# Top-k attention stage: head sums on ScalarE, a later reciprocal on VectorE, and another order of the steps

## The chip, the cores and the metric

One core of one Trainium2 chip runs the whole program. The metric is device time in microseconds. The kernel before took 1450.26 us (median of three runs, 1448.52 to 1450.58).

## What is computed

The program is four layers of gated cross-attention and feed-forward on x (64 sequences of 64 tokens, 128 channels) with a context of 64 rows of 96 channels for each sequence. The change lies in the second attention layer. Cut to what matters:

```
Q = (x_text @ Wq).reshape(Bb, Tt, H, DH)            # H = 4 heads, DH = 32
K = (x_vision @ Wk).reshape(Bb, Gg, H, DH)
scores = jnp.einsum('bthd,bghd->bhtg', Q, K) / np.sqrt(DH)
topv, topi = jax.lax.top_k(scores, K_TOP)           # 32 of 64
probs = jax.nn.softmax(topv, axis=-1)
attn = jnp.zeros_like(scores).at[bi, hi, ti, topi].set(probs)
attn_mean = attn.mean(axis=1)
V = x_vision @ Wv
c_t = jnp.einsum('btg,bgd->btd', attn_mean, V) * text_mask[..., None]
scale_in, shift_in = jnp.split(c_t @ W_film_in + b_film_in, 2, axis=-1)
scale_out, shift_out = jnp.split(c_t @ W_film_out + b_film_out, 2, axis=-1)
```

Behind it come a convolution over the sequence, a feed-forward block and a norm. They are the same on both sides of the change.

## The kernel before

The 4096 tokens are 32 tiles of 128 (two sequences each). The function `attention_ssm` writes, for each engine, a list of steps, one for each tile; the engines run their lists in the order written and meet through semaphores only. Tile t has the buffer `s = t % 2`, and the tile before has `o`. So a step of an engine holds pieces of several tiles: where `pe_step(t)` says `pe_scores(e, t + 1, o)`, it makes the scores of the next tile.

For one tile the work is:

- GpSimd (`norm`, L1534) normalizes x into `k.xn`, ScalarE keeps a copy of it as `U` (`act_keep_u`), and TensorE turns it (`pe_turn`). ScalarE copies the result to `k.xnT`.
- TensorE makes queries and keys (`pe_query`, `pe_keys`). ScalarE copies the keys four times, each time scaled with a column of `head_of` that leaves one head, so that `kbd` has a block for each head; the scores are then two products with 256 columns (`pe_scores`, L1967). ScalarE copies them to `W` (L1859) and GpSimd adds the mask (`mask_scores`).
- VectorE takes the 32 largest of 64 for each head in four rounds (`topk_round`): MAX8 (L1703) finds eight, MATCH_REPLACE8 (L1709) marks them in `W2`. After half of the first round GpSimd negates the maximum (`negate_max`), and ScalarE takes the exponentials of the row (L1879).
- VectorE sets to zero what was not taken (L1744), sums each head (L1750) and takes the reciprocal (L1752). ScalarE multiplies the reciprocal with the text mask (L1848) and scales the four heads (L1851).
- TensorE adds the heads up and turns them (`pe_attn`, L1975), ScalarE copies the result (L1892), TensorE multiplies it with the values (`pe_context`, L1983), ScalarE copies that (L1896), and TensorE makes the FiLM terms: a product that adds the bias row (`pe_film_bias`, L1988), then the product itself (`pe_film`, L1992), both of 512 columns. ScalarE copies them out (L1902, L1903), and GpSimd modulates (`modulate`).

In the first 13 steps GpSimd also gathers the rows of the feed-forward layer ahead (`route.pool_pair`), and VectorE adds them to x (`route.dve_pair`). After the last tile VectorE runs `k.perturb`, the preparation of the next layer's weights, while TensorE convolves; then VectorE copies the convolution out (L1770).

Of the kernel before, what the change touches and what calls it, by code (L numbers as in the profile page):

```python
# [1406 lines left out]
def attention_ssm(k, io, freed, route):  # L1407
# [23 lines left out]
    head_of = cv.f32(H)  # L1431
# [10 lines left out]
    kbd = cv.f32(2, 2, H, CTX)  # L1442
# [3 lines left out]
    m8 = cv.f32(4, H, 8)  # L1446
    nm, sums, rec = cv.f32(2, H), cv.f32(2, H), cv.f32(2, H)
# [19 lines left out]
    e_done, sel_done, n_step, a_done = sem("exp"), sem("selected"), sem("norm_step", 2 * TILES), sem("attn")  # L1467
# [58 lines left out]
    def rstd(e, t, s):  # L1526

        two, rs = k.veps[:, 0, 2 * s:2 * s + 2], k.rstd[:, 0, 2 * s:2 * s + 2]
        e.wait_ge(ln_mv_done.sem, ln_mv_done.at(t + 1))
        nc.gpsimd.tensor_tensor(two, k.mv[:, 0, s, 1:2].to_broadcast([P, 2]), k.eps2[:], ALU.add).then_inc(ln_ve_done.sem, 1)  # L1530
        e.wait_ge(ln_ve_done.sem, ln_ve_done.at(t + 1))
        nc.gpsimd.tensor_tensor(rs, two, k.half[:, 0:2], ALU.pow).then_inc(ln_rstd_done.sem, 1)

    def norm(e, t, s):  # L1534

        e.wait_ge(ln_rstd_done.sem, ln_rstd_done.at(t + 1))
        if not (isinstance(t, int) and t < 2):
            e.wait_ge(xt_full.sem, xt_full.at(t - 1))
            e.wait_ge(u_kept.sem, u_kept.at(t - 1))
        e.nop(nofuse=True)  # L1540
        nc.gpsimd.tensor_scalar(k.xn[:, s, 0, :], k.x[:, t, :], k.mv[:, 0, s, 0:1], k.rstd[:, 0, 2 * s:2 * s + 1],
                                ALU.subtract, ALU.mult).then_inc(ln_out_done.sem, 1)
        nc.gpsimd.tensor_scalar(XS[:, t, :], k.x[:, t, :], k.mv[:, 0, s, 0:1], k.rstd[:, 0, 2 * s + 1:2 * s + 2],
# [22 lines left out]
    def pool_step(e, t, s):  # L1566

        o = 1 - s
        negate_max(e, t, s)
        if more(t, 1):  # L1570
            mask_scores(e, t + 1, o)
        if more(t, 3):
            norm(e, t + 3, o)
        if more(t, 2):
            e.wait_ge(v_full.sem, v_full.at(t + 1))
            e.nop(nofuse=True)
            ctx_copy(t + 2, s)
        if isinstance(t, int) and t < route.PAIRS:
# [15 lines left out]
    def pool(e):  # L1594
# [5 lines left out]
        for t in range(4):  # L1600
            rstd(e, t, t % 2)
            if t < 3:
                norm(e, t, t % 2)
# [24 lines left out]
        e.wait_ge(u_kept.sem, u_kept.at(TILES))  # L1628
# [3 lines left out]
        e.wait_ge(ln_out_done.sem, ln_out_done.at(TILES))  # L1632
# [21 lines left out]
    def dve_prep(e):  # L1654
# [37 lines left out]
    def topk_round(e, t, s, r):  # L1692
# [29 lines left out]
    def dve_step(e, t, s):  # L1722
# [7 lines left out]
        topk_round(e, t, s, 0)  # L1730
        if isinstance(t, int) and 2 <= t < 16:
# [1580 lines left out]
```

## Time and profile before

| | |
|---|---|
| runs | 1450.26 us median (1448.52 to 1450.58) |
| profiled execution: time, span | 1442.74 us, 1441.0 us |
| busy share of the span | PE 90%, DVE 75%, ACT 63%, POOL 48% |
| granted TensorE clock, mean | 0.967 of full speed |

In the profile PE is TensorE's products and PEld its weight loads, DVE is VectorE, ACT is ScalarE, POOL is GpSimd. Full speed of the TensorE clock is 2.4 GHz; 0.5 is 1.2 GHz. L1859 is line 1859 of the kernel before. The stage of the change runs from about 464 to 686 us of the span.

### The profile page before, as it was taken

The numbers are of one execution on the slowest core, as the hardware profiler recorded it, in microseconds if no ns is written. First come the engines' busy times: TensorE is split into PE (matmuls) and PEld (weight loads), VectorE is DVE, ScalarE is ACT, GpSimd is POOL, SyncE is SP. The second block draws the span as 40 slices with busy tenths as digits, with TensorE's granted clock in tenths as the row PEclk, the third lists the DMA queues.
The fourth block names the chain that finished last, engine by engine and source line by source line (L and its number), as shares of the span: only waits on it lengthen the run. The fifth ranks groups of instructions, "written<-read, shape, count | busy, mean of one in ns | idle before, by whom it ended". The sixth has DMA issues, their size and how long they took to land.

```text
span 1441.0 us, 48806 instructions
## 1 busy us (share of the span) xinstructions
PE 1302.8 (90%) x17517; PEld 1002.8 (70%) x17517; DVE 1073.8 (75%) x4453; ACT 900.9 (63%) x1997; POOL 692.7 (48%) x1233
## 2 busy tenths in 40 slices
PE   6999999999866888888788899989999999999997
PEld 5788888888645444444555667677777777788885
DVE  5887888887452999999989544358899998766664
ACT  5666666566435877887133455545888898756553
POOL 3655555567463988664576221123334333433330
PEclk9999999999878999999999999989999999999999
DMA  8050000000443002600200100000000000000000
GB/s 197 3 131 0 0 0 1 3 26 15 127 148 112 20 19 70 132 0 1 68 4 1 39 0 0 0 1 2 3 1 0 1 3 3 2 10 7 7 16 23
DMA packets 67151, 43.14 MB, mean 30 GB/s; under 512 B 24746, under 2 KB 63492, under 8 KB 66884
## 3 DMA queue, kind: packets, MB, share of 16 engines
q1 hardware_dynamic: 58628, 33.97, 9.5%
q0 software_dynamic: 2048, 4.20, 0.9%
q10 hardware_dynamic: 6336, 3.15, 0.7%
q8 instruction: 84, 1.38, 0.4%
q14 instruction: 55, 0.45, 0.1%
HBM read 28.71 MB, written 12.58 MB: 29 GB/s over the span
## 4 chain that ended last, share of the span: by engine, by line
PE 36%; DVE 21%; ACT 7%; issue 6%; POOL 1%; SPq 1%; DMA 1%; DVEq 0%; ACTq 0%; POOLq 0%
DVE arena L1709 5%; PE ps L2332 4%; PE ps L2680 4%; DVE arena L1703 4%; PE ps L2323 4%; PE ps L2687 3%; PE ps L2761 3%; PE ps L2674 2%; PE ps L2741 2%; PE ps L2730 2%; PE ps L2749 2%; PE ps L2833 2%; DVE xn L682 1%; PE ps L2802 1%; ACT arena L2904 1%
## 5 line engine op out<-in xcount | busy, mean ns | idle before, releaser
L3193 POOL TENSOR_TENSOR arena<-arena 128x512 f32<-128x512 f32 x64 | 67.8, 1060 | 110.9 <-DVE arena L3115 110.9
L1709 DVE MATCH_REPLACE8 arena<-arena 128x64 f32<-128x64 f32 x512 | 101.8, 209 | 0.5 <-issue 0.2
L2185 DVE TENSOR_SCALAR_CACHE_REDUCE thr_hits<-thr_abs,thr_candidate 128x512 bf16<-128x512 f32 (+1 forms) x248 | 101.7, 475 | 0.0
L2680 PE MATMUL ps<-arena,toeplitz 96*128 96x128 f32 x512 | 72.2, 285 | 8.8 <-ACT arena L2914 6.0
L2332 PEld LDWEIGHTS ps<-arena,toeplitz 128*128 128x128 f32 x512 | 63.4, 192 | 21.8 <-issue 12.2
L1703 DVE MAX8 arena<-arena 128x8 f32<-128x64 f32 x512 | 76.1, 212 | 2.7 <-issue 1.9
L2405 ACT ACTIVATE toeplitz<-ps,arena 128x512 f32<-128x512 f32 x64 | 42.3, 685 | 56.8 <-PE ps L2323 56.7
L620 POOL TENSOR_TENSOR arena<-arena 128x1024 f32<-128x1024 f32 x32 | 61.4, 1919 | 31.0 <-DVE arena L561 31.0
L542 DVE TENSOR_REDUCE arena<-ps 128x16 f32<-128x1024 f32 x32 | 39.1, 1222 | 49.3 <-PE ps L361 49.2
L2680 PEld LDWEIGHTS ps<-arena,toeplitz 96*128 96x128 f32 x512 | 63.9, 196 | 14.4 <-issue 8.4
L390 PEld LDWEIGHTS ps<-arena 128*64 128x64 f32 x1024 | 60.3, 139 | 19.2 <-issue 11.0
L3167 POOL TENSOR_TENSOR ln_veps<-ln_mv,eps 128x1 f32<-128x1 f32 x64 | 12.2, 190 | 127.9 <-DVE ln_mv L2953 127.9
L2674 PE MATMUL ps<-xnT,toeplitz 128*128 128x128 f32 x512 | 69.8, 280 | 1.2 <-ACT xnT L2848 1.2
L2761 PE MATMUL ps<-arena 128*64 128x128 f32 x1024 | 67.8, 273 | 3.1 <-ACT arena L2860 3.1
L2687 PE MATMUL ps<-toeplitz,arena 96*64 96x256 f32 x512 | 70.3, 396 | 0.0
L2761 PEld LDWEIGHTS ps<-arena 128*64 128x64 f32 x1024 | 59.9, 136 | 14.8 <-ACT arena L2860 7.0
L2332 PE MATMUL ps<-arena,toeplitz 128*128 128x128 f32 x512 | 67.6, 277 | 1.0 <-ACT toeplitz L2405 1.0
L3089 DVE TENSOR_REDUCE arena<-ps 128x8 f32<-128x512 f32 x64 | 43.8, 685 | 32.8 <-PE ps L2749 32.6
L674 POOL TENSOR_TENSOR ln_veps<-ln_mv,eps 128x4 f32<-128x4 f32 x24 | 5.3, 220 | 128.0 <-DVE ln_mv L668 128.0
L341 PE MATMUL ps<-arena 96*128 96x128 f32 x512 | 65.2, 281 | 0.0
L390 PE MATMUL ps<-arena 128*64 128x128 f32 x1024 | 64.1, 277 | 1.2 <-ACT arena L461 1.2
L2674 PEld LDWEIGHTS ps<-xnT,toeplitz 128*128 128x128 f32 x512 | 63.8, 196 | 1.7 <-ACT xnT L2848 1.5
(472 smaller groups left out, 4108.0 us busy)
## 6 DMA issues: line engine op xcount, KB each, us to landing
toeplitz<-ssm_toeplitz_scratch SPq DMA_DIRECT2D x2, 2048.0 KB, 17.7
arena<-L_ffn_packed SPq DMA_DIRECT2D x24, 128.5 KB, 3.3
toeplitz<-L_ffn_packed SPq DMA_DIRECT2D x24, 128.5 KB, 2.2
f_rows<-arena SPq DMA_DIRECT2D x2, 1536.0 KB, 9.5
f_outs<-arena ACTq DMA_DIRECT2D x12, 256.0 KB, 2.5
ssm_toeplitz_scratch<-ssm_padded_kernel SPq DMA_DIRECT2D x1, 2048.0 KB, 11.5
out<-x_res SPq DMA_DIRECT2D x8, 256.0 KB, 2.3
arena<-ctx SPq DMA_DIRECT2D x2, 768.0 KB, 6.0
```

What stands on the lines that cost most here:

```text
L341: last = nc.tensor.matmul(ps[:, c // 4, c % 4 * P:(c % 4 + 1) * P], w_k[0:DC, c * P:(c + 1) * P], cg[0:DC, s, :], start=True, stop=True)
L390: last = nc.tensor.matmul(ps[64 * b:64 * b + 64, 2, 0:D], OT[:, b, c, :], w_o[:, b, c, :], start=(c == 0), stop=(c == C - 1))
L620: nc.gpsimd.tensor_tensor(PR_heads, PR_heads, rc.unsqueeze(2).to_broadcast([P, HEADS, CTX]), ALU.mult).then_inc(s_prob.sem, 1)
L1703: ins = V.max(m8[:, r, h, :], src[:, s, h, :])
L1709: ins = V.match_replace(W2[:, s, h, :], m8[:, r, h, :], src[:, s, h, :], TAKEN)
L2185: ins = V.tensor_scalar(self.hits[:, j, at:at + n], self.abs[:, at:at + n], self.cand[:, c:c + 1].bitcast(F32), 0.0, ALU.is_ge, ALU.add, a ...
L2332: last = nc.tensor.matmul(ps[:, 3 + x % 2, j * P:(j + 1) * P], hT[:, u % 3, j * P:(j + 1) * P], w2[:, x, c, :], start=(c == 0 and j == 0), ...
L2674: last = T_.matmul(ps[:, 1, c * P:(c + 1) * P], weights[phase].q[:, c * P:(c + 1) * P], xnT[:, s * P:(s + 1) * P], start=True, stop=True)
L2680: last = T_.matmul(ps[:, 0, c * P:(c + 1) * P], weights[phase].k[0:DC, c * P:(c + 1) * P], cg[0:DC, s, :], start=True, stop=True)
L2687: last = T_.matmul(ps[64 * m:64 * m + 64, 5, 256 * b:256 * b + 256], cg[0:DC, s, b * CTX:(b + 1) * CTX], by_parity[0:DC, m, :, :], start=T ...
L2761: last = T_.matmul(ps[64 * m:64 * m + 64, 0, 0:D], OT[:, m, c, :], w_o[:, m, c, :], start=(c == 0), stop=(c == C - 1))
L3193: G_.tensor_tensor(probs, probs, rc[:, s, :].unsqueeze(2).to_broadcast([P, heads, CTX]), ALU.mult).then_inc(s_prob.sem, 1)
```

## The change

The sum of each head is taken by ScalarE from the 32 values that the four rounds found: `m8` now keeps them per head, and `act_sums` takes their exponentials with a sum as a second output. VectorE no longer sums; its reciprocal of tile t - 1 stands behind the first round of tile t. GpSimd multiplies it with the mask. ScalarE's order is new: sums first, exponentials of tile t ahead of the scaling of tile t - 1, FiLM copies two tiles behind. GpSimd normalizes straight into `U`. The keys are copied once, and the scores are eight products of 32 rows, one for each head and sequence, with their results in the free columns of banks 0 to 3, so that the scores wait until those banks' copies are made. The bias product is made twice; the second starts the sum again. Line numbers behind the change differ by up to some 30.

```diff
-    kbd = cv.f32(2, 2, H, CTX)
+    kT = cv.f32(2, P)
-    m8 = cv.f32(4, H, 8)
+    m8 = cv.f32(2, H, 4, 8)
...
+    def mask_inverse(e, t, s):
+        e.wait_ge(rec_done.sem, rec_done.at(t + 1))
+        nc.gpsimd.tensor_scalar(rec[:, s, :], rec[:, s, :], tmask[:, t:t + 1], None, ALU.mult).then_inc(r_done.sem, 1)
...
     def pool_step(e, t, s):
         o = 1 - s
+        if more(t, 3):
+            add_eps(e, t + 3, o)
         negate_max(e, t, s)
+        if more(t, 3):
+            deviations(e, t + 3, o)
+        if t > 0:
+            mask_inverse(e, t - 1, o)
         if more(t, 1):
             mask_scores(e, t + 1, o)
...
-        if more(t, 4):
-            rstd(e, t + 4, s)
-        if not (isinstance(t, int) and t == 0):
-            modulate(e, t - 1, o)
+        if t > 1:
+            modulate(e, t - 2, s)
...
     def dve_step(e, t, s):
...
         topk_round(e, t, s, 0)
+        if not (isinstance(t, int) and t == 0):
+            inverse_sums(e, t - 1, o)
...
-        head_sums(e, t, s)
-
-    def head_sums(e, t, s):
-        V = nc.vector
-        e.wait_ge(sel_done.sem, sel_done.at(t + 1))
-        V.tensor_reduce(sums[:, s, :], EX[:, s, :, :], AX.X, ALU.add).then_inc(n_step.sem, 1)
-        e.wait_ge(n_step.sem, n_step.at(2 * t + 1))
-        V.reciprocal(rec[:, s, :], sums[:, s, :]).then_inc(n_step.sem, 1)
+
+    def inverse_sums(e, t, s):
+        e.wait_ge(sum_done.sem, sum_done.at(t + 1))
+        e.nop(nofuse=True)
+        nc.vector.reciprocal(rec[:, s, :], sums[:, s, :]).then_inc(rec_done.sem, 1)
...
     def act_keys(e, t, s):
         e.wait_ge(k_full.sem, k_full.at(t + 1))
-        for h in range(H):
-            last = nc.scalar.activation(kbd[:, s, :, h, :], ps[:, 2, 0:P].rearrange("p (b j) -> p b j", b=2), ACT.Copy,
-                                        scale=head_of[:, h:h + 1])
-        last.then_inc(k_laid.sem, 1)
+        nc.scalar.copy(kT[:, s, :], ps[:, 2, 0:P]).then_inc(k_laid.sem, 1)
...
+    def act_sums(e, t, s):
+        e.wait_ge(tk.sem, tk.at(16 * t + 16))
+        if not (isinstance(t, int) and t < 2):
+            e.wait_ge(rec_done.sem, rec_done.at(t - 1))
+        for h in range(H):
+            found = m8[:, s, h, :, :].rearrange("p r n -> p (r n)")
+            last = nc.scalar.activation(found, found, ACT.Exp,
+                                        bias=nm[:, s, h:h + 1], scale=SCALE, accum_out=sums[:, s, h:h + 1])
+        last.then_inc(sum_done.sem, 1)
...
     def act_step(e, t, s):
         o = 1 - s
-        film = not (isinstance(t, int) and t == 0)
+        chosen = not (isinstance(t, int) and t == 0)
+        if chosen:
+            act_sums(e, t - 1, o)
+        if more(t, 2):
+            e.wait_ge(xt_full.sem, xt_full.at(t + 3))
+            nc.scalar.copy(k.xnT[:, s, 0:P], ps[:, 0, 0:P]).then_inc(xt_laid.sem, 1)
+            act_keys(e, t + 2, s)
+        if not (isinstance(t, int) and t < 2):
+            act_film(e, t - 2, s)
         if more(t, 1):
             act_scores(e, t + 1, o)
         e.wait_ge(v_full.sem, v_full.at(t + 1))
         nc.scalar.copy(vs[0:CTX, s, :, :].rearrange("p b d -> p (b d)"), ps[0:CTX, 4, 0:2 * D]).then_inc(v_laid.sem, 1)
-        if film:
-            act_scale(e, t - 1, o)
         if more(t, 2):
-            e.wait_ge(xt_full.sem, xt_full.at(t + 3))
-            nc.scalar.copy(k.xnT[:, s, 0:P], ps[:, 0, 0:P]).then_inc(xt_laid.sem, 1)
-            act_keys(e, t + 2, s)
-        if film:
-            act_turned(e, t - 1, o)
+            act_query(e, t + 2, s)
         e.wait_ge(nm_done.sem, nm_done.at(t + 1))
         for h in range(H):
             last = nc.scalar.activation(EX[:, s, h, :], W[:, s, h, :], ACT.Exp, bias=nm[:, s, h:h + 1], scale=SCALE)
         last.then_inc(e_done.sem, 1)
-        if film:
+        if chosen:
+            act_scale(e, t - 1, o)
+        if chosen:
+            act_turned(e, t - 1, o)
+        if chosen:
             act_context(e, t - 1, o)
-        if more(t, 2):
-            act_query(e, t + 2, s)
-        if more(t, 3):
-            act_keep_u(e, t + 3, o)
-        if film:
-            act_film(e, t - 1, o)
...
     def pe_query(e, t, s):
...
+        if not (isinstance(t, int) and t < 2):
+            e.wait_ge(s_laid.sem, s_laid.at(t))
     def pe_scores(e, t, s):
...
+        if more(t, 1):
+            e.wait_ge(xt_laid.sem, xt_laid.at(t + 2))
+            e.wait_ge(k_laid.sem, k_laid.at(t + 2))
         for b in range(2):
-            last = T.matmul(ps[64 * b:64 * b + 64, 3, 0:H * CTX], qT[:, s, 64 * b:64 * b + 64], flat(kbd[:, s, b, :, :]), start=True, stop=True)
+            toks = slice(64 * b, 64 * b + 64)
+            for h in range(H):
+                rows = slice(DH * h, DH * h + DH)
+                last = T.matmul(ps[toks, h, SC:SC + CTX], qT[rows, s, toks], kT[rows, s, toks], start=True, stop=True)
     def pe_film_bias(e, t):
         e.wait_ge(f_laid.sem, f_laid.at(t))
+        for n in range(1):
+            T.matmul(ps[:, 7, :], first_row, wfraw, start=True, stop=True)
         T.matmul(ps[:, 7, :], first_row, wfraw, start=True, stop=False)
```

**ScalarE, one step late in the tile loop.** Lines before: L1848 and L1851 mask and scale, L1873 is xnT, L1831 the keys, L1892 the turned attention, L1879 the exponentials, L1896 the context, L1837 the query, L1843 keeps `U`, L1902 is the first FiLM copy. Before:

```order
L1848 ACTIVATE arena<-arena 128x4
L1851 ACTIVATE arena<-arena 128x64 x4
L1873 COPY xnT<-ps 128x128
L1831 ACTIVATE arena<-ps,arena 128x2x64 x4
L1892 COPY arena<-ps 64x128
L1879 ACTIVATE arena<-arena 128x64 x4
L1896 COPY arena<-ps 128x128
L1837 COPY arena<-ps 128x128
L1843 COPY arena<-xn 128x128
L1902 COPY arena<-ps 128x256
```

And now, with L1848 the sums, L1876 xnT, L1835 the keys, L1909 and L1910 FiLM, L1866 the scores, L1883 the values, L1839 the query, L1888 the exponentials, L1858 the scaling, L1899 the turned attention and L1903 the context:

```order
L1848 ACTIVATE arena<-arena 128x32 x4
L1876 COPY xnT<-ps 128x128
L1835 COPY arena<-ps 128x128
L1909 COPY arena<-ps 128x256
L1910 COPY arena<-ps 128x256
L1866 COPY arena<-ps 128x256
L1883 COPY arena<-ps 64x256
L1839 COPY arena<-ps 128x128
L1888 ACTIVATE arena<-arena 128x64 x4
L1858 ACTIVATE arena<-arena 128x64 x4
L1899 COPY arena<-ps 64x128
L1903 COPY arena<-ps 128x128
```

xnT and keys stood between scaling and turned copy, and the exponentials between turned and context copy; now scaling, turned copy and context copy follow one another, and the sums, xnT and the keys open the next step.

**TensorE, the same step.** L1967 the scores, L2004 the values, L1949 the turn of xn, L1954 the keys, L1988 the bias, L1975 the turn of the attention, L1983 the context, L1959 the query, L1992 FiLM. Before:

```order
L1967 MATMUL ps<-arena 64x256 x2
L2004 MATMUL ps<-arena 64x128 x2
L1949 MATMUL ps<-ident,xn 128x128
L1954 MATMUL ps<-ctxT,arena 128x128
L1988 MATMUL ps<-arena,ssm_cross_product 128x512
L1975 MATMUL ps<-ident,arena 64x128 x4
L1983 MATMUL ps<-arena 128x64 x2
L1959 MATMUL ps<-xnT,arena 128x128
L1992 MATMUL ps<-arena 128x512
```

And now, with L1959 the turn of `U`, L1964 the keys, L2013 FiLM, L1986 the scores, L2030 the values, L1972 the query, L2008 and L2009 the bias, L1994 the turn of the attention and L2002 the context:

```order
L1959 MATMUL ps<-ident,arena 128x128
L1964 MATMUL ps<-ctxT,arena 128x128
L2013 MATMUL ps<-arena 128x512
L1986 MATMUL ps<-arena 64x64 x8
L2030 MATMUL ps<-arena 64x128 x2
L1972 MATMUL ps<-xnT,arena 128x128
L2008 MATMUL ps<-arena,ssm_cross_product 128x512
L2009 MATMUL ps<-arena,ssm_cross_product 128x512
L1994 MATMUL ps<-ident,arena 64x128 x4
L2002 MATMUL ps<-arena 128x64 x2
```

The query moved from behind the context product to ahead of the bias, the scores from two products to eight, and the FiLM product to the next step.

**VectorE, the start of a tile.** Before, with L1744 the selection, L1750 the head sum and L1752 the reciprocal of the tile that ends:

```order
L1744 SCALAR_TENSOR_TENSOR arena<-arena 128x256
L1750 TENSOR_REDUCE arena<-arena 128x4
L1752 RECIPROCAL arena<-arena 128x4
L1703 MAX arena<-arena 128x8 x4
L1709 MATCH_REPLACE arena<-arena 128x64 x4
L1715 BN_STATS ln_stat<-x_res 128x6
```

And now, with the first round in L1708 and L1714:

```order
L1708 MAX arena<-arena 128x8 x4
L1714 MATCH_REPLACE arena<-arena 128x64 x4
L1756 RECIPROCAL arena<-arena 128x4
L1720 BN_STATS ln_stat<-x_res 128x6
L1708 MAX arena<-arena 128x8 x4
```

The head sum is gone, and the reciprocal of the tile before stands behind the first round.

## Rows read from the trace of the kernel before

**Rows 1.** Windows: us, busy time and instructions of each engine, clock, DMA, GB/s
```profile
464.00:575.00 111.00, 88.11 (x437) 50.34 (x436) 107.60 (x858) 88.69 (x338) 97.83 (x165) 0.95 0.13 35
575.00:645.00 70.00, 60.52 (x294) 33.84 (x293) 67.14 (x542) 57.49 (x224) 46.18 (x91) 0.95 0.33 68
...
598.60:602.00 3.40, 2.15 (x15) 1.68 (x15) 3.40 (x34) 3.33 (x16) 2.74 (x5) 1.00 0.24 19
602.10:605.50 3.40, 3.40 (x10) 1.44 (x10) 2.92 (x21) 1.37 (x5) 1.45 (x4) 0.51 0.00 0
```

**Rows 2.** Chain of waits, 580 to 686 us, shares by line
```profile
by line: DVE arena L1709 24.4%; DVE arena L1703 20.5%; issue 14.2%; PE ps L1975 5.1%; DVE arena L1744 4.9%; DVE arena L1750 4.9%; ACT arena L1851 4.7%; PE ps L1992 4.3%; PE ps L1983 2.4%; PE ps L1959 1.6%; PE ps L1967 1.5%; PE ps L2004 1.2%
```

**Rows 3.** Timeline of VectorE: start us, us, engine, line, operation, out<-in, count
```profile
610.84 0.42 DVE L1750 TENSOR_REDUCE arena<-arena 128x4 f32<-128x256 f32 x1
611.29 0.18 DVE L1752 RECIPROCAL arena<-arena 128x4 f32<-128x4 f32 x1
...
617.46 0.42 DVE L1750 TENSOR_REDUCE arena<-arena 128x4 f32<-128x256 f32 x1
```

**Rows 4.** Timeline of ScalarE, one step
```profile
612.04 0.37 ACT L1859 COPY arena<-ps 128x256 f32<-128x256 f32 x1
...
612.58 0.30 ACT L1848 ACTIVATE arena<-arena 128x4 f32<-128x4 f32 x1
612.91 1.06 ACT L1851 ACTIVATE arena<-arena 128x64 f32<-128x64 f32 x4
613.88 0.24 ACT L1873 COPY xnT<-ps 128x128 f32<-128x128 f32 x1
614.03 1.14 ACT L1831 ACTIVATE arena<-ps,arena 128x128 f32<-128x128 f32 x4
615.15 0.26 ACT L1892 COPY arena<-ps 64x128 f32<-64x128 f32 x1
615.31 1.06 ACT L1879 ACTIVATE arena<-arena 128x64 f32<-128x64 f32 x4
616.28 0.25 ACT L1896 COPY arena<-ps 128x128 f32<-128x128 f32 x1
616.59 0.27 ACT L1837 COPY arena<-ps 128x128 f32<-128x128 f32 x1
616.82 0.30 ACT L1843 COPY arena<-xn 128x128 f32 x1
...
618.50 0.37 ACT L1859 COPY arena<-ps 128x256 f32<-128x256 f32 x1
```

**Rows 5.** Timeline of TensorE, the same step
```profile
612.59 1.02 PE L1988 MATMUL ps<-arena,ssm_cross_product 128*128 128x512 f32 x2
614.03 1.09 PE L1975 MATMUL ps<-ident,arena 128*64 128x128 f32 x8 [0.41 <-ACT arena L1851]
...
616.07 0.49 PE L1959 MATMUL ps<-xnT,arena 128*128 128x128 f32 x2
```

**Rows 6.** Timeline of TensorE, scores of the first attention layer
```profile
300.84 1.16 PE L361 MATMUL ps<-arena 64*64 64x64 f32 x64
```

**Rows 7.** Timeline of ScalarE, the last tile
```profile
686.31 1.07 ACT L1851 ACTIVATE arena<-arena 128x64 f32<-128x64 f32 x4
688.55 0.26 ACT L1892 COPY arena<-ps 64x128 f32<-64x128 f32 x1 [1.18 <-PE ps L1975]
689.57 0.27 ACT L1896 COPY arena<-ps 128x128 f32<-128x128 f32 x1 [0.76 <-PE ps L1983]
```

**Rows 8.** Timeline of GpSimd, the same line in two steps with gathers
```profile
485.30 0.24 POOL L1559 TENSOR_SCALAR arena<-arena 128x4 f32<-128x4 f32 x1
...
492.66 0.25 POOL L1559 TENSOR_SCALAR arena<-arena 128x4 f32<-128x4 f32 x1
```

**Rows 9.** Timeline of VectorE: end of tile 0's rounds, last reciprocal, first convolution copy
```profile
468.51 0.22 DVE L1709 MATCH_REPLACE8 arena<-arena 128x64 f32<-128x64 f32 x1
...
685.30 0.18 DVE L1752 RECIPROCAL arena<-arena 128x4 f32<-128x4 f32 x1
...
712.91 4.27 DVE L1770 COPY arena<-ps 128x512 f32<-128x512 f32 x7
```

More of the change, by code:

```diff
@@ L1445, in attention_ssm @@
     EX = cv.f32(2, H, CTX)
-    m8 = cv.f32(4, H, 8)
-    nm, sums, rec = cv.f32(2, H), cv.f32(2, H), cv.f32(2, H)
+    m8 = cv.f32(2, H, 4, 8)
+    nm, rec = cv.f32(2, H), cv.f32(2, H)
+    sums, raw, inv = cv.f32(2, H), cv.f32(2, 2), cv.f32(2, 2)
     vs = cv.f32(2, 2, D)
@@ L1524, in ctx_copy, with add_eps, deviations @@
         nc.gpsimd.tensor_copy(cg[:, s, :], k.ctxT[:, bass.ts(t, P)]).then_inc(c_laid.sem, 1)
[L1526 to L1528 removed]
+    def add_eps(e, t, s):
         e.wait_ge(ln_mv_done.sem, ln_mv_done.at(t + 1))
[L1530 removed]
+        nc.gpsimd.tensor_tensor(raw[:, s, :], k.mv[:, 0, s, 1:2].to_broadcast([P, 2]), k.eps2[:], ALU.add).then_inc(ln_ve_done.sem, 1)
+    def deviations(e, t, s):
         e.wait_ge(ln_ve_done.sem, ln_ve_done.at(t + 1))
[L1532 removed]
+        nc.gpsimd.tensor_tensor(inv[:, s, :], raw[:, s, :], k.half[:, 0:2], ALU.pow).then_inc(inv_done.sem, 1)
+    def mask_inverse(e, t, s):
+        e.wait_ge(rec_done.sem, rec_done.at(t + 1))
+        nc.gpsimd.tensor_scalar(rec[:, s, :], rec[:, s, :], tmask[:, t:t + 1], None, ALU.mult).then_inc(r_done.sem, 1)
     def norm(e, t, s):
[L1536 to L1541, printed above, removed]
+        e.wait_ge(inv_done.sem, inv_done.at(t + 1))
+        nc.gpsimd.tensor_scalar(U[:, t, :], k.x[:, t, :], k.mv[:, 0, s, 0:1], inv[:, s, 0:1],
                                 ALU.subtract, ALU.mult).then_inc(ln_out_done.sem, 1)
[L1543 removed]
+        nc.gpsimd.tensor_scalar(XS[:, t, :], k.x[:, t, :], k.mv[:, 0, s, 0:1], inv[:, s, 1:2],
                                 ALU.subtract, ALU.mult).then_inc(b_out.sem, 1)
@@ L1599, in pool @@
             ctx_copy(t, t)
[L1600 to L1603, printed above, removed]
+        for t in range(3):
+            add_eps(e, t, t % 2)
+            deviations(e, t, t % 2)
+            norm(e, t, t % 2)
         mask_scores(e, 0, 0)
@@ L1701, in topk_round @@
                 e.nop(nofuse=True)
+            if r == 0 and half == 0 and not (isinstance(t, int) and t < 2):
+                e.wait_ge(sum_done.sem, sum_done.at(t - 1))
+                e.nop(nofuse=True)
             for h in (2 * half, 2 * half + 1):
-                ins = V.max(m8[:, r, h, :], src[:, s, h, :])
+                ins = V.max(m8[:, s, h, r, :], src[:, s, h, :])
             ins.then_inc(tk.sem, 1)
@@ L1944, in attention_ssm @@
     T = nc.tensor
+    SC = 384
     def pe_turn(e, t, s):
@@ L1958, in pe_query @@
         e.wait_ge(q_laid.sem, q_laid.at(t))
+        if not (isinstance(t, int) and t < 2):
+            e.wait_ge(s_laid.sem, s_laid.at(t))
+            e.nop(nofuse=True)
         T.matmul(ps[:, 1, 0:P], wq, k.xnT[:, s, 0:P], start=True, stop=True).then_inc(q_full.sem, 1)
@@ L1996, in pe_step @@
         o = 1 - s
-        film = not (isinstance(t, int) and t == 0)
+        chosen = not (isinstance(t, int) and t == 0)
+        if more(t, 2):
+            pe_turn(e, t + 2, s)
+            pe_keys(e, t + 2, s)
+        if not (isinstance(t, int) and t < 2):
+            pe_film(e, t - 2, s)
         if more(t, 1):
@@ L2012, in pe_step @@
             pe_context(e, t - 1, o)
-        if more(t, 2):
-            pe_query(e, t + 2, s)
-        if film:
-            pe_film(e, t - 1, o)
     def pe_mask(e):
@@ L2039, in pe @@
     def pe(e):
-        pipelined_tiles(e, lambda t, s: pe_step(e, t, s), tail=4)
-        pe_film_bias(e, TILES - 1)
+        for t in range(TILES):
+            pe_step(e, t, t % 2)
+        pe_film(e, TILES - 2, 0)
         pe_attn(e, TILES - 1, 1)
         pe_context(e, TILES - 1, 1)
+        pe_film_bias(e, TILES - 1)
         pe_film(e, TILES - 1, 1)
```

51 lines of the change are left out of this document (22 added, 29 removed).

## The prediction

> **What bounds the kernel now.** I read the windows first, to see who is full in the top-k stage (464 to 686 us), then the chain of waits there, then the timelines of VectorE, ScalarE and TensorE over one tile. The windows [rows 1] show VectorE busy 107.6 of 111 us and then 67.1 of 70: it has next to no idle time. The chain of waits of the second half [rows 2] is mostly VectorE's two top-k lines, L1709 with 24.4% and L1703 with 20.5%, but ScalarE's scaling (L1851) and TensorE's products (L1975, L1992, L1983) stand in it too. So a second engine is close. The timelines say which: one tile takes VectorE 617.46 - 610.84 = 6.62 us, from one head sum to the next [rows 3], and takes ScalarE 618.50 - 612.04 = 6.46 us from one score copy to the next [rows 4]. The reader should see that ScalarE's round has hardly a hole. While TensorE turns the attention tile (1.09 us) [rows 5], ScalarE lays the next tile's xnT and four key copies, 613.88 to 615.15; while TensorE makes the context product, ScalarE does the exponentials, 615.31 to 616.28 [rows 4]. Its order of work hides TensorE's answers.
>
> **What the change takes from VectorE.** The head sum L1750 goes: 611.29 - 610.84 = 0.45 us per tile [rows 3]. The reciprocal is no longer behind a sum that has just been written, which I price at 0.1 us less, between nothing and its whole 0.18. VectorE's round would be 6.62 - 0.55 = 6.1 us, if nothing made it wait.
>
> **What it does to GpSimd.** It gains one small multiplication per tile, 0.24 us like L1559 [rows 8]. In the first tiles, where it issues the gathers, its round is now 492.66 - 485.30 = 7.36 us [rows 8], and would be 7.6.
>
> **What it does to ScalarE: the term that decides.** An engine works in its order. The new order puts scaling, turned copy and context copy directly behind one another at the end of a step, with nothing between them, and starts the next step with the sums, then xnT, keys, scores, query. Each of scores and query is also one trip to TensorE and back. I add the round up from the sums of one tile to the sums of the next:
>
> 1. Four exponentials over 32 columns with a sum. An instruction over 4 columns takes 0.30 us, and four over 64 hold the engine 616.28 - 615.31 = 0.97 us [rows 4]; halving the columns saves little, so 0.9. What the sum output costs is not in the trace. Below: nothing. Above: each is like one more instruction, another 0.97. A gain is excluded, since no instruction goes. I take 0.4, nearer to nothing, since no second pass over the data is asked for. Together 1.3 us.
> 2. xnT copy to keys copy 614.03 - 613.88 = 0.15, and one key copy, which is now a copy like the query's, 0.27 [rows 4]: 0.42 us.
> 3. TensorE's 32-row scores, for which ScalarE waits: 0.06 from ScalarE's end to TensorE's start (612.91 + 1.06 = 613.97 [rows 4] to 614.03 [rows 5]) and 0.03 back (614.03 + 1.09 = 615.12 to 615.15 [rows 4, 5]). The product itself: 64 records of 64x64 took 1.16 us [rows 6], so 16 records take about 0.45. Upper end: the eight products run one after the other like the eight records of 1.09 us [rows 5], 1.1. Lower end: 0.29, a quarter of the 1.16. I take 0.45, since different heads use different rows as in [rows 6]. Together 0.55 us. The FiLM copies, moved here, lie in this wait.
> 4. Score copy 0.37 us [rows 4].
> 5. Query: the product now waits for the score copy; 0.06 + 0.49 + 0.03 [rows 5] = 0.58 us. The value copy lies in this wait.
> 6. Query copy, which holds the engine 616.82 - 616.59 = 0.23 us [rows 4].
> 7. Exponentials 0.97 us.
> 8. Scaling, turn, turned copy, context product, context copy, with nothing between them. The last tile of the kernel before runs exactly this: from 686.31 to 689.57 + 0.27 = 689.84 [rows 7], 3.53 us.
>
> The sum is 7.95 us. 2.7 us of that are TensorE's, and its clock is at half for a tenth of this stage (granted 0.95 [rows 1]); a tenth of 2.7 would be 0.27, of which some falls into covered work. I take 0.15: **8.1 us per tile**, against 6.1 for VectorE and 7.6 for GpSimd. ScalarE becomes the bound.
>
> TensorE agrees: the second bias product is another 1.02 us [rows 5]. It lies between query product and attention turn, where TensorE has 0.23 + 0.97 + 1.07 + 0.15 = 2.4 us until the scaling is done, and both bias products need 2.04. I cost it at nothing; without that cover it would be 1 us per tile. The FiLM product, another one of 512 columns, lies behind the context copy beside items 1 and 2 (1.7 us).
>
> Waits added on VectorE: its reciprocal waits for the sums of the tile before, and the three later rounds of top-k queue behind it. Even with nothing overlapped, 6.1 + 1.3 + 0.1 = 7.5 is below 8.1, so it idles some 2 us per tile and delays nobody. What frees VectorE and GpSimd is thus worth nothing.
>
> *A rule weighed.* [rows 6] gives 16 records 0.45 us. The Trainium skill, "TensorEngine Tiling (Array Packing)", Key Properties, says that different tiles of the array compute in parallel, but that a change of the tiling mode drains TensorE. By its count, eight tiles of 32x64 against four of 64x64, the scores would take half as long, an estimate that gives 31 x 0.23 = 7 us less; by its drains they would cost more. No row here shows a 32-row product.
>
> *A second rule.* TensorE was busy 2.15 of 3.40 us before the granted clock fell to 0.51 [rows 1]. The Trainium skill, "TensorE: Matmul & The Clock Gate", Part 1, says that sustained activity holds the clock at 2.4 GHz. By that the doubled product would remove the 0.15, 31 x 0.15 = 4.7 us less; the trace speaks half against it, since the clock falls although TensorE is busy 60.5 of 70 us [rows 1].
>
> **The sum.** The first sums can start when VectorE has finished tile 0's rounds, 468.51 + 0.22 = 468.7 us [rows 9]. Steps 1 to 29 are full: 29 x 8.1 = 234.9. Step 30 lacks xnT, keys and query but waits for the FiLM product: 7.1. Step 31 lacks the scores too: 6.5. The last sums start at 717.2, and the last reciprocal ends 1.3 + 0.2 later, at 718.7; before it ended at 685.30 + 0.18 = 685.5 [rows 9]. **+33 us.** Behind it VectorE's weight perturbation follows as before, until the copies at 712.91 [rows 9]; the tail of TensorE grows by the bias product, now ahead of the last FiLM product, but VectorE is the later one there. On the profiled execution's 1442.74 us this gives 1476; its own median was 7.5 us above that execution, 1450.26, so the median forecast is **1483.5 us**. Lower ends (sum output free, scores 0.29, no clock loss) give 7.4 per tile, 1462; upper ends (0.97, 1.1 and 0.27) give 9.4, 1524. The likely part of this is 1465 to 1505.
>
> **The rivals.**
> - *Cheaper on the bound (faster).* If VectorE alone sets the pace, 18 tiles behind the gathers gain 0.5 us each, 9 us: 1441; with the first 13 too, 1434. For it: VectorE is full today [rows 1]. Against it: it holds only if ScalarE's round stays below 6.1, so if 2 us of my eight items were covered; items 7 and 8 alone are 4.5. Chance 0.07.
> - *No change.* ScalarE's round comes to 6.9, today's mean: 1450. Chance 0.03.
> - *GpSimd sets the first half.* ScalarE's round is about 6.6, and GpSimd's 7.6 binds over 13 tiles against some 7.1 now: 1456. Chance 0.05.
> - *Dear sums or scores.* The sum output costs a whole instruction slot, or the eight score products run in series: 9.2 per tile, 34 us more than the forecast: 1517. For it: neither operation is in the trace. Chance 0.13.
> - *The forecast:* 0.72.
>
> **How the numbers follow.** About 0.2%, 3 us, can be told from no change here. Faster 0.07, same 0.03, slower 0.90. The range leaves out the first two rivals (0.10) and some of the last: 1456 to 1516.
>
> **What would show it.** In the changed profile: from one L1848 group (the sums) to the next 8.1 us on ScalarE; idle time of ScalarE before the turned copy near 1.2 us and before the context copy near 0.8, as [rows 7] have it; VectorE idle some 2 us per tile, ended by ScalarE ahead of the reciprocal L1756; the chain of waits in ScalarE and TensorE with hardly any top-k line. Wrong if VectorE stays full with 6.1 us per tile; the size is wrong where the sums hold ScalarE other than 1.3 us or the scores TensorE other than 0.45.

## The result, and the profile after

The changed kernel takes 1483.18 us (median of four runs, 1481.51 to 1485.17) against 1449.39 us for the kernel before on the same chip (1447.29 to 1450.58): a ratio of 1.027, 95% interval 1.0243 to 1.0297, slower. The forecast was 1483.5. The profiled execution took 1485.17 us with a span of 1483.4; its own excess over the profiled execution of before is 42.4 us, of which 33.8 are the medians' and the rest lies in where the two executions stand to their medians (2.0 above, 6.6 below).

Windows of the changed kernel, in the same columns as [rows 1]; the loop now runs from about 470 to 733 us:

```profile
476.00:575.00 99.00, 75.18 (x507) 42.99 (x507) 79.41 (x651) 65.69 (x296) 81.08 (x140) 0.98 0.06 17
575.00:645.00 70.00, 52.89 (x363) 30.13 (x369) 51.57 (x434) 47.00 (x214) 42.09 (x87) 1.00 0.47 101
```

No engine is full any more. VectorE fell from 67.1 to 51.6 of 70 us, TensorE from 60.5 to 52.9. When everybody has holes, the bound is a chain that passes between engines, and the chain of waits from 580 to 717 us says which:

```profile
by line: issue 14.1%; PE ps L1994 13.5%; ACT arena L1888 13.2%; ACT arena L1858 11.9%; PE ps L2002 7.5%; ACT arena L1848 6.9%; PE ps L2013 6.4%; PE ps L1972 5.6%; PE ps L1986 5.1%; ACT arena L1866 3.9%; PE ps L1959 3.0%; PE ps L1964 2.6%; A
```

The two top-k lines that headed [rows 2] are not among these; ScalarE's lines and the TensorE products it waits for are. ScalarE is not full either (47.0 of 70 us): its round is its work and its waits together. VectorE, in the groups of the loop (476 to 731 us; count, busy time, mean ns, idle time ahead and what ended it):

```profile
L1756 DVE RECIPROCAL arena<-arena 128x4 f32<-128x4 f32 x31 | 5.5, 178 | 54.0 <-ACT arena L1848 54.0
```

54.0 us over 31 tiles, 1.74 each, stand ahead of the reciprocal, ended by ScalarE's sums. One step of ScalarE (start, us, engine, line, operation, idle time ahead):

```profile
618.17 0.32 ACT L1848 ACTIVATE arena<-arena 128x32 f32<-128x32 f32 x1
618.40 0.19 ACT L1848 ACTIVATION_READ_ACCUMULATOR arena<-arena 128x1 f32 x1
618.49 0.30 ACT L1848 ACTIVATE arena<-arena 128x32 f32<-128x32 f32 x1
...
619.40 0.24 ACT L1876 COPY xnT<-ps 128x128 f32<-128x128 f32 x1
619.55 0.26 ACT L1835 COPY arena<-ps 128x128 f32<-128x128 f32 x1
...
620.69 0.37 ACT L1866 COPY arena<-ps 128x256 f32<-128x256 f32 x1 [0.34 <-DVE arena L1708]
621.05 0.37 ACT L1883 COPY arena<-ps 64x256 f32<-64x256 f32 x1
621.85 0.27 ACT L1839 COPY arena<-ps 128x128 f32<-128x128 f32 x1 [0.43 <-PE ps L1972]
622.01 1.06 ACT L1888 ACTIVATE arena<-arena 128x64 f32<-128x64 f32 x4
622.98 1.05 ACT L1858 ACTIVATE arena<-arena 128x64 f32<-128x64 f32 x4
625.21 0.26 ACT L1899 COPY arena<-ps 64x128 f32<-64x128 f32 x1 [1.18 <-PE ps L1994]
626.23 0.27 ACT L1903 COPY arena<-ps 128x128 f32<-128x128 f32 x1 [0.76 <-PE ps L2002]
626.40 0.32 ACT L1848 ACTIVATE arena<-arena 128x32 f32<-128x32 f32 x1
...
634.40 0.27 ACT L1903 COPY arena<-ps 128x128 f32<-128x128 f32 x1 [0.76 <-PE ps L2002]
634.82 0.32 ACT L1848 ACTIVATE arena<-arena 128x32 f32<-128x32 f32 x1
```

ACTIVATION_READ_ACCUMULATOR is the instruction that reads out the sum. From sums to sums: 626.40 - 618.17 = 8.23 us, then 634.82 - 626.40 = 8.42. The waits of 1.18 and 0.76 us ahead of turned and context copy are those of [rows 7], now in every tile instead of in the last one alone. The wait put down to L1708 ahead of the score copy is not VectorE's: what that copy needs of the top-k was done a tile earlier, and the thing that comes last is the score product. TensorE in the same step:

```profile
617.81 0.39 PE L1964 MATMUL ps<-ctxT,arena 128*128 128x128 f32 x2
618.07 1.12 PE L2013 MATMUL ps<-arena 128*128 128x512 f32 x2
620.05 0.38 PE L1986 MATMUL ps<-arena 32*64 32x64 f32 x16 [0.86 <-ACT arena L1835]
620.36 0.65 PE L2030 MATMUL ps<-arena 128*64 128x128 f32 x4
621.35 0.46 PE L1972 MATMUL ps<-xnT,arena 128*128 128x128 f32 x2 [0.34 <-ACT arena L1866]
621.65 1.02 PE L2008 MATMUL ps<-arena,ssm_cross_product 128*128 128x512 f32 x2
622.51 1.02 PE L2009 MATMUL ps<-arena,ssm_cross_product 128*128 128x512 f32 x2
624.08 1.09 PE L1994 MATMUL ps<-ident,arena 128*64 128x128 f32 x8 [0.55 <-ACT arena L1858]
```

TensorE waits for ScalarE ahead of scores, query and turn, and ScalarE for TensorE behind each of them and again for the context: in each of these trips one of the two works while the other stands. Both bias products end 0.55 us before the turn may start, so they are covered, as forecast.

The 42.4 us between the two profiled executions lie in three places. *Entry, +6.8:* VectorE's first MAX8 of the loop starts at 470.00 us instead of 463.23. *The loop, +40.3:* from there to the start of the last reciprocal 262.4 us instead of 222.1. *Behind it, -4.7:* 751.0 us to the end of the span instead of 755.7.

### The profile page after: what moved, and what is told of

It is laid out like the page before. It is cut to its first block, busy times and chain, and to the rows that moved or that the text cites. A ratio compares the mean times of both kernels' runs of the same rounds, so it can differ in the third digit from the quotient of the medians.

```text
span 1483.4 us, 49589 instructions
## 1 busy us (share of the span) xinstructions
PE 1324.7 (89%) x17933; PEld 1017.0 (69%) x17965; DVE 1060.4 (71%) x4416; ACT 897.3 (60%) x2093; POOL 701.0 (47%) x1265
## 4 chain that ended last, share of the span: by engine, by line
PE 42%; ACT 13%; DVE 8%; issue 7%; SPq 1%; POOL 1%; DMA 0%; ACTq 0%; DVEq 0%; another core or an unknown queue 0%; POOLq 0%
PE ps L2355 4%; PE ps L2703 4%; PE ps L2346 4%; PE ps L2710 3%; PE ps L2784 3%; PE ps L1994 2%; ACT arena L1888 2%; PE ps L2697 2%; ACT arena L1858 2%; PE ps L2753 2%; PE ps L2764 2%; PE ps L2856 2%; PE ps L2772 2%; PE ps L2013 2%; PE ps L2002 1%
## 5 line engine op out<-in xcount | busy, mean ns | idle before, releaser
L1714 DVE MATCH_REPLACE8 arena<-arena 128x64 f32<-128x64 f32 x512 | 102.1, 211 | 0.5 <-issue 0.2
L1708 DVE MAX8 arena<-arena 128x8 f32<-128x64 f32 x512 | 76.4, 213 | 2.3 <-issue 1.5
L390 PEld LDWEIGHTS ps<-arena 128*64 128x64 f32 x1024 | 60.3, 140 | 19.2 <-issue 10.9
L348 PE MATMUL ps<-xnT,arena 128*128 128x128 f32 x512 | 62.6, 275 | 1.6 <-DVE x_res L533 0.6
```

Source lines behind the costliest of these rows:

```text
L348: last = nc.tensor.matmul(ps[:, 2 + c // 4, c % 4 * P:(c % 4 + 1) * P], w_q[:, c * P:(c + 1) * P], k.xnT[:, s, 0:P], start=True, stop=True)
L390: last = nc.tensor.matmul(ps[64 * b:64 * b + 64, 2, 0:D], OT[:, b, c, :], w_o[:, b, c, :], start=(c == 0), stop=(c == C - 1))
L1708: ins = V.max(m8[:, s, h, r, :], src[:, s, h, :])
L1714: ins = V.match_replace(W2[:, s, h, :], m8[:, s, h, r, :], src[:, s, h, :], TAKEN)
```

## The experiments

Theory: ScalarE's in-order round, in which each trip to TensorE stands uncovered, is the bound, and it is the order that uncovers them. Rivals: VectorE's new wait for the sums; GpSimd; the second bias product; the sums' own price. Rounds, in us, run from one selection on VectorE (L1744 before, L1751 after) to the next, and are means over tiles 1 to 13, the first half, and 15 to 29, the second half, in the profile (before 7.22 / 6.77, after 8.37 / 8.31). Ratios are to the kernel before on the same chip.

**1. One bias product.**

```diff
-        for n in range(1):
-            T.matmul(ps[:, 7, :], first_row, wfraw, start=True, stop=True)
```

> The changed kernel with the bias product made once. Theory (ScalarE's round of about 8.3 us is a sum of work and uncovered trips to TensorE; the bias product lies beside the exponentials and the scaling): the time stays within 0.4% of the changed kernel's 1483 us, and a round stays at 8.2 to 8.4 us. Rival (the second bias product lies on the path): 31 rounds lose about 0.85 us each, 1457 us. If TensorE's clock falls more often without the product, 3 to 8 us more than 1483.

1487.29 us, ratio 1.0313 (1.0277 to 1.0349); rounds 8.62 / 8.50. Taking work from TensorE made no round shorter: the product is not on the path. From 575 to 700 us TensorE's wait ahead of the turn grew from 0.55 to 1.41 us per tile, and ScalarE's behind it stayed (1.18 and 1.17). The rounds even grew (8.2 to 8.4 expected). Windows of this run, of the loop and of one piece of it:

```profile
575.00:645.00 70.00, 46.81 (x330) 27.14 (x330) 51.90 (x437) 46.21 (x207) 40.91 (x84) 0.95 0.45 99
...
617.00:620.80 3.80, 2.00 (x11) 1.00 (x10) 3.77 (x33) 2.40 (x10) 3.44 (x9) 1.00 0.01 2
620.95:624.30 3.35, 3.35 (x25) 1.73 (x23) 1.13 (x10) 1.95 (x12) 0.56 (x2) 0.50 0.00 0
```

TensorE was busy 2.00 of 3.80 us, and the granted clock then fell to its lower level; the clock was at that level for 41.0 us of this loop, and for 10.9 us (at its start) with two products. The loop is 268.5 us against 262.4. Where the clock stays up the rounds are the same: the five from tile 3 on take 8.55, 8.08, 8.58, 8.12 and 8.43 us with one product, and 8.55, 8.09, 8.57, 8.14 and 8.42 with two. The round of tile 14, in which the clock falls, and the one behind it take 8.46 and 9.13 against 8.18 and 8.64. So in this order the second product pays for itself through the clock, by some 6 us in these two profiles; the intervals of the two ratios overlap, so the times alone don't show it.

**2. Scaling ahead of the exponentials**, with two bias products and with one:

```diff
+        if chosen:
+            act_scale(e, t - 1, o)
         e.wait_ge(nm_done.sem, nm_done.at(t + 1))
         for h in range(H):
             last = nc.scalar.activation(EX[:, s, h, :], W[:, s, h, :], ACT.Exp, bias=nm[:, s, h:h + 1], scale=SCALE)
         last.then_inc(e_done.sem, 1)
         if chosen:
-            act_scale(e, t - 1, o)
```

> The changed kernel with ScalarE's scaling of tile t - 1 ahead of the exponentials of tile t, as before the change; the bias product stays doubled. Theory: the exponentials (0.97 us) now cover ScalarE's wait for the turned attention (1.18 us), but both bias products (1.9 us behind the query) end about 0.5 us after the scaling and hold the turn: a round of about 7.85 us, 15 us less, 1468 us (1460 to 1476). Rival (VectorE's wait for the sums sets the time): no difference, 1483 us.

> Scaling ahead of the exponentials as in e2_scale_first, and the bias product made once. Theory: the exponentials' whole 0.97 us is covered, a round of about 7.4 us, 30 us less than the changed kernel: 1453 us (1447 to 1462). Rival (VectorE's wait for the sums sets the time): 1483 us.

Two products: 1464.84 us, ratio 1.0138 (1.0115 to 1.0162), rounds 7.82 / 7.70. One: 1455.16 us, 1.0082 (1.0053 to 1.0111), rounds 7.72 / 7.34. Exchanging two neighbours on ScalarE gives back half of the loss, because the turn of the attention now runs while ScalarE does 0.97 us of exponentials. TensorE and ScalarE with two products:

```profile
623.79 1.02 PE L2009 MATMUL ps<-arena,ssm_cross_product 128*128 128x512 f32 x2
624.74 1.09 PE L1994 MATMUL ps<-ident,arena 128*64 128x128 f32 x8
```

```profile
624.26 1.05 ACT L1890 ACTIVATE arena<-arena 128x64 f32<-128x64 f32 x4
625.87 0.26 ACT L1899 COPY arena<-ps 64x128 f32<-64x128 f32 x1 [0.55 <-PE ps L1994]
```

The wait ahead of the turned copy is 0.55 us instead of 1.18, and the turn starts right behind the second bias product; with one product the wait is 0.22 us per tile (3.7 us over 17 tiles, 575 to 700 us). So now the second bias product costs 0.36 us per tile in the second half (0.10 in the first): its cover was the wait that went.

**3. The reciprocal behind the third round of top-k** instead of the first, which gives the sums two more rounds of VectorE's time:

```diff
         topk_round(e, t, s, 0)
-        if not (isinstance(t, int) and t == 0):
-            inverse_sums(e, t - 1, o)
...
         topk_round(e, t, s, 2)
+        if not (isinstance(t, int) and t == 0):
+            inverse_sums(e, t - 1, o)
```

> The changed kernel with VectorE's reciprocal behind the third round of top-k in place of the first, so that two more rounds can run before VectorE waits for ScalarE's sums. Theory (VectorE only waits for ScalarE): within 0.5% of 1483 us, and VectorE's idle time moves to another wait without getting less. Rival (the reciprocal's wait holds up the rounds queued behind it and sets the time): about 2 us per tile less, 1425 us.

1486.74 us, ratio 1.0305 (1.0275 to 1.0335), rounds 8.30 / 8.32. The loop takes 262.4 us, as in the changed kernel. VectorE's selection (467 to 723 us):

```profile
L1751 DVE SCALAR_TENSOR_TENSOR arena<-arena 128x256 f32<-128x256 f32 x32 | 13.6, 426 | 49.5 <-ACT arena L1888 49.1
```

The largest idle time on the page, VectorE's 54.0 us ahead of the reciprocal, has gone from there (1.5 us are left behind ScalarE's sums) and stands ahead of the selection, ended by ScalarE's exponentials, without any effect on the loop: it is a consequence, not the cause.

**4. Every part of the change but the second bias product, in an order that covers the trips.** Cut to ScalarE's part; TensorE's list and two of its waits (the turn of xn waits for the scores of tile t instead of t - 1, the scores no longer for the next tile's keys) follow from it.

```diff
         if chosen:
             act_sums(e, t - 1, o)
-        if more(t, 2):
-            e.wait_ge(xt_full.sem, xt_full.at(t + 3))
-            nc.scalar.copy(k.xnT[:, s, 0:P], ps[:, 0, 0:P]).then_inc(xt_laid.sem, 1)
-            act_keys(e, t + 2, s)
-        if not (isinstance(t, int) and t < 2):
-            act_film(e, t - 2, s)
...
+        if not (isinstance(t, int) and t < 2):
+            act_film(e, t - 2, s)
+        if chosen:
+            act_scale(e, t - 1, o)
         if more(t, 2):
-            act_query(e, t + 2, s)
+            e.wait_ge(xt_full.sem, xt_full.at(t + 3))
+            nc.scalar.copy(k.xnT[:, s, 0:P], ps[:, 0, 0:P]).then_inc(xt_laid.sem, 1)
+            act_keys(e, t + 2, s)
...
-        if chosen:
-            act_scale(e, t - 1, o)
         if chosen:
             act_turned(e, t - 1, o)
+        if more(t, 2):
+            act_query(e, t + 2, s)
         if chosen:
             act_context(e, t - 1, o)
```

> All parts of the change (sums on ScalarE, the later reciprocal, the mask on GpSimd, 32-row scores, one key copy) with one bias product, and an order in which every trip to TensorE has work beside it: sums, scores, values, FiLM, scaling, xnT, keys, exponentials, turned copy, query, context; on TensorE scores, values, FiLM, turn, keys, bias, attention, query, context. Theory (the order costs, not the parts): ScalarE's round falls to about 6.3 us; GpSimd's 7.6 us bind in the 13 tiles with gathers; the loop takes about 214 to 225 us, so within 0.7% of the kernel before. Rival (the parts themselves cost, the sums and the wait of the reciprocal): a round stays above 7.2 us, over 1% slower than before.

1439.22 us (1435.1 to 1439.97), ratio 0.9948 (0.9927 to 0.9968): 0.5% below the kernel before, clear of the interval. Rounds 7.58 / 6.11. ScalarE, one round of it:

```profile
618.28 0.32 ACT L1848 ACTIVATE arena<-arena 128x32 f32<-128x32 f32 x1
...
620.86 1.06 ACT L1858 ACTIVATE arena<-arena 128x64 f32<-128x64 f32 x4 [0.19 <-POOL arena L1537]
621.83 0.24 ACT L1884 COPY xnT<-ps 128x128 f32<-128x128 f32 x1
621.98 0.26 ACT L1835 COPY arena<-ps 128x128 f32<-128x128 f32 x1
622.14 1.07 ACT L1888 ACTIVATE arena<-arena 128x64 f32<-128x64 f32 x4
623.11 0.26 ACT L1899 COPY arena<-ps 64x128 f32<-64x128 f32 x1
623.52 0.27 ACT L1839 COPY arena<-ps 128x128 f32<-128x128 f32 x1 [0.16 <-PE ps L1972]
624.13 0.27 ACT L1903 COPY arena<-ps 128x128 f32<-128x128 f32 x1 [0.34 <-PE ps L2002]
624.47 0.32 ACT L1848 ACTIVATE arena<-arena 128x32 f32<-128x32 f32 x1
```

The turned copy has no wait left, the score copy none; what remains is 0.19 us for GpSimd ahead of the scaling, and 0.16 and 0.34 us for TensorE. The same instructions, the sums among them, fit into 6.19 us. In the first half 7.58 is GpSimd's, with the mask multiplication and the gathers, the 7.6 of the prediction: from 490 to 560 us it waits for another engine once, for 0.7 us, and otherwise stands only between its own issues. There the change does cost, 0.36 us per tile, which the second half more than returns. The windows of this run from 464 to 560 and from 580 to 660 us:

```profile
464.00:560.00 96.00, 77.35 (x509) 45.53 (x509) 85.30 (x698) 68.43 (x306) 85.56 (x147) 0.88 0.08 21
580.00:660.00 80.00, 74.51 (x535) 43.27 (x535) 77.69 (x679) 70.47 (x327) 61.72 (x132) 1.00 0.30 62
```

In the second half VectorE is busy 77.7 of 80 us, full again, with the 6.1 us per tile that the prediction gave it, and TensorE 74.5.

**5. The sums back on VectorE**, in the changed order (a tensor_reduce behind the selection, no act_sums):

```diff
+        e.wait_ge(sel_done.sem, sel_done.at(t + 1))
+        V.tensor_reduce(sums[:, s, :], EX[:, s, :, :], AX.X, ALU.add).then_inc(sum_done.sem, 1)
...
-        if chosen:
-            act_sums(e, t - 1, o)
```

> The changed kernel with the head sums back on VectorE behind the selection (0.45 us more there) and without ScalarE's four sums. Theory: ScalarE's round loses 1.23 us of work, but its wait for the scores then lasts until TensorE has made the FiLM product behind the context copy (1.5 us from the context copy), so only 0.5 to 0.7 us per tile come back: a round of 7.6 to 7.8 us, 15 to 22 us less than the changed kernel. Rival (the round is a plain sum of ScalarE's work): 1.23 us per tile, 38 us less.

1462.42 us, ratio 1.0105 (1.0072 to 1.0138), rounds 7.44 / 7.62. Of the sums' 1.23 us only 0.69 come back in the second half (8.31 - 7.62), and 0.93 in the first (8.37 - 7.44). ScalarE there:

```profile
618.13 0.27 ACT L1837 COPY arena<-ps 128x128 f32<-128x128 f32 x1
619.19 0.37 ACT L1909 COPY arena<-ps 128x256 f32<-128x256 f32 x1 [0.79 <-PE ps L2012]
```

The FiLM copies, which found their product ready behind the sums, now wait 0.79 us for it: the sums had been hiding a fourth trip.

**6. The covered order with two bias products.** The diff to experiment 4 is that of experiment 1, reversed.

> The covered order (e5_covered_order: every part of the change but the second bias product, with each trip of ScalarE's round lying beside other work) with the bias product issued twice again. In the change as made the second product cost nothing (e1_single_bias without it was no faster), and the theory says why: TensorE stood idle for ScalarE in every round. In e5_covered_order TensorE is nearly full in the second half, so there the same product should come onto the path: about 0.85 us more per tile for tiles 15 to 29 (6.11 to about 6.95), nothing in tiles 1 to 13, where GpSimd's round of 7.58 sets the pace; about 13 us more in all, 1452 us, and the clock no lower than before. The rival, that the product is free wherever it stands, says 1439 us again; the other, that it raises the granted clock by keeping TensorE busy, says below 1439.

1448.18 us, ratio 1.0025 (1.0007 to 1.0043), rounds 7.55 / 6.81: nothing in the first half, where nine rounds in a row take 7.61 to 7.63 us, and 0.70 us per tile in the second (expected 0.85). The loop is 227.1 us against 214.8 without it, though its clock was at half for 10.2 us against 23.9. So the product is free only where a wait covers it: it returned some 0.2 us per tile in the changed order, costs 0.36 with the scaling first, 0.70 with all trips covered. Here the sums stand on ScalarE and the kernel is 0.25% slower than before; in experiment 5, without them but in the changed order, it is 1.05% slower. So the order costs more than the sums do.

**7. A copy of the kernel before, run once.**

> The kernel before, once more, for the spread of one profiled execution. The tile loop's start (463.2 us in the first profile, 470.0 in the changed kernel's) is expected to move by some us with the share of TensorE's half clock ahead of it, if the changed kernel's 6.8 us there are the clock's; the loop itself within 3 us of 222, and what is behind the last reciprocal near 755 us.

1445.58 us; the loop starts at 463.25 us and takes 221.6, and 759.0 follow the last reciprocal (755.7 in the profile shown). The last figure, expected near 755, moves by 3.3 us with no change at all.

## Why the prediction was right, and where its steps missed

**The bound: right, and shown.** The forecast was that ScalarE's round replaces VectorE's. Experiment 3 rules VectorE's wait out, experiment 1 the bias product. Experiment 2 gives half of the loss back by order alone, and experiment 6, with every part of the change, all but 0.25%; without the second bias product (experiment 4) the time is below the kernel before. In experiments 4 and 6 TensorE's order and some of its waits change with ScalarE's. VectorE's work per tile is the 6.1 us of the forecast (51.57 of 70 us, at 8.31 a tile), and it idles 1.74 where some 2 were forecast. GpSimd's 7.6 appears where nothing slower hides it.

**The round: 8.1 forecast, 8.37 and 8.31 measured.** By item, in the step from 618.17 to 626.40:

| item | forecast | measured |
|---|---|---|
| 1 sums | 1.3 | 619.40 - 618.17 = 1.23 |
| 2 xnT, keys | 0.42 | 0.41 |
| 3 scores, trip | 0.55 | 0.24 + 0.38 + 0.26 = 0.88 |
| 4 score copy | 0.37 | 0.37 |
| 5 query, trip | 0.58 | 0.29 + 0.46 + 0.04 = 0.79 |
| 6 query copy | 0.23 | 0.16 |
| 7 exponentials | 0.97 | 0.97 |
| 8 scaling to context copy | 3.53 | 3.52 |
| clock | 0.15 | 0 |

The items that were read from a row of the same sequence (4, 7, 8) hold within 0.01 us. The two operations that no row showed came out well: the sums are four pairs, an exponential and a separate read of the sum, and a pair takes 0.30 us from start to start, where the exponential alone takes 0.21 to 0.23 of it; 16 records of 32-row scores take 0.38 (forecast 0.45). These items add up to 8.33; the context copy and the next sums overlap by 0.10, which leaves 8.23.

**The mis-sized term is the hand-over.** The prediction took 0.06 us from ScalarE's end to TensorE's start and 0.03 back, from the attention turn; ahead of the scores and the query it is 0.24 and 0.29, and the way back from the scores is 0.26. The two trips together are 0.54 us longer than forecast. The trace shows what stands in that time. The weight load of the attention turn carries its wait itself; so does that of FiLM, and both start 0.05 us after the ScalarE instruction that releases them. Ahead of the scores and the query the change added waits (`pe_scores`, `pe_query`), and TensorE's queue works off two wait instructions of their own behind the release: the score copy ends at 621.06, the waits L1970 and L1971 run at 621.10 and 621.25, and the weight load starts at 621.32. In the 21 and 22 such trips recorded from 490 to 670 us it starts 0.22 us after the release (median). ScalarE's score copy, too, stands behind two instructions that hold its waits (L1864 and L1865, at 620.52 and 620.61). So the longer trips are those with more waits ahead of the product. That the waits are the cause is read from the trace and not tested, since no run changes them alone, and the ends of products are modelled.

Also missed: every second step is about 0.2 us longer (8.42 against 8.23), all of it between the context copy and the sums, which overlap by 0.10 us in one step (626.50 to 626.40) and lie 0.15 apart in the other (634.67 to 634.82). ScalarE runs its steps in a loop of two tiles (`pipelined_tiles`, L63), and the loop's register and branch instructions (L67, 634.41 to 634.70) stand in the longer gap; the prediction has no term for them. Against that stands the clock term of 0.15, which was not there.

**The sum.** From the first sums, 475.81, to the last, 730.98, are 255.2 us; the forecast was 248.5, 6.7 short: 29 rounds by 0.24 each, less 0.2 in steps 30 and 31, which took 6.84 and 6.55 (7.1 and 6.5 forecast). The start, forecast unchanged, was 7.1 us late in this execution. The clock is where that shows: windows of the 19 us ahead of the loop, and of the rest of it,

```profile
451.00:470.00 19.00, 16.96 (x68) 11.29 (x68) 2.67 (x4) 4.58 (x13) 0.83 (x2) 0.50 0.14 43
...
481.00:733.00 252.00, 192.27 (x1281) 108.41 (x1279) 191.39 (x1593) 168.36 (x759) 161.81 (x312) 1.00 0.15 35
```

The granted clock stood at half for 30.7 us from 450.2 on, 19.8 of them ahead of the loop and mostly in products of the layer before. From the start of the span to the loop the clock was at half for 60.8 us here. The seven other profiles with changed code have 41.0 to 51.2 us there and start the loop at 461.8 to 467.3, the two of the kernel before 41.0 and 44.4 and start it at 463.2, so the late start goes with the clock, and is this execution's luck more than the change's. **Behind the loop** the forecast was no change; it was 4.7 us less. 1.8 of them lie in the weight perturbation, 25.6 us from the end of the reciprocal to the convolution copy against 27.4 [rows 9]. Its small operations are slow while GpSimd adds up 512 columns: GpSimd and VectorE of the changed kernel,

```profile
745.38 10.13 POOL L1619 TENSOR_TENSOR arena<-arena 128x512 f32<-128x512 f32 x8
```

```profile
743.70 0.17 DVE L2308 TENSOR_TENSOR arena<-arena 128x4 f32<-128x4 f32 x1
...
745.53 1.26 DVE L2302 TENSOR_TENSOR arena<-arena 8x128 f32<-8x128 f32 x1
```

and in the kernel before those additions (L1613) came earlier against the perturbation, and the line with 4 columns (L2285) took 1.20 us instead of 0.17. The other 2.9 us are no more than the copy of the kernel before moved by itself. So the profiled execution grew by 42.4 us and not by 33: the loop was 6.7 us longer than forecast and began 7 us late, and the tail was 4.7 shorter. The medians, +33.8, meet the forecast because the two profiled executions lie 2.0 above and 6.6 below theirs. The mechanism is right and the round to 3%; the agreement to 0.3 us is luck.

**The two rules.** The scores as eight tiles took 0.38 us. The Trainium skill, "TensorEngine Tiling (Array Packing)", Key Properties, has different tiles compute in parallel and a change of mode drain the array: by the first the estimate was 0.23, by the second more than 0.45; the row lies between. Its 16 records start within 0.16 us, the 8 of the attention turn about 0.11 apart, so the trace agrees that the tiles run side by side. The value product, of another mode, starts 0.31 us behind the scores (620.05 to 620.36), ahead of their modelled end at 620.43, so no drain shows there.

The clock was 1.00 from 481 to 733 us with two bias products, and fell again and again with one (0.95 from 575 to 645 us, experiment 1). By "TensorE: Matmul & The Clock Gate", Part 1, of the Trainium skill, sustained activity holds the upper level, and these two runs agree; the estimate from it, 4.7 us, taken against the clock of the kernel before, is near the 6 us between the two loops. The mean over a stage doesn't tell it: before, with TensorE busy 60.5 of 70 us, the clock fell [rows 1], and with 52.9 of 70 it no longer did.

## What to carry to other kernels

In a pipeline of in-order engines, the place of an instruction can be worth more than its duration: exchanging two neighbours gave back half of this loss, and the same instructions in a covering order turned 2.7% slower into 0.25%, without the second bias product into 0.5% faster. Before an operation is moved off the full engine, add up the receiving engine's round with every trip to another engine priced open, check what work stands between each request and its answer, and count the waits that are written ahead of each product. The longest idle time on a page may be only an effect: move it, and see whether the round changes.

## What the runs showed of the hardware

- An ACTIVATE with a sum output shows as two instructions; the read (ACTIVATION_READ_ACCUMULATOR) lasts 0.19 us, and delays the next ACTIVATE by some 0.09 (0.30 us a pair; 0.21 to 0.23 to the read).
- A product whose weight load carries its wait started 0.05 us after the ScalarE instruction that released it, four scaling ACTIVATEs (624.03 to 624.08) or a single copy (626.50 to 626.55); with one wait instruction of its own ahead of it, 0.10 (625.47 to 625.57, the context), and with two left to work off, 0.24 and 0.29.
- VectorE operations of 4 to 128 columns took 0.16 to 0.28 us alone and about 1.2 us while GpSimd added 512 columns, near the length of one such addition (10.13 / 8 = 1.27).
- A product that computes nothing new shortened a loop by 6 us where TensorE had holes (busy 52.9 of 70 us with it), and lengthened one by 12 where it was nearly full (74.5 of 80 without it).
